# HGRN stage of a four-stage transformer kernel: gates of all chunks first, output gate in four banks, LayerNorm in pieces with its full rows on ScalarE

### What does this kernel compute?

```
x = x + hgrn(layernorm(x));  x = x + swiglu_ffn(layernorm(x))
x = x + attention(layernorm(x));  x = x + lora_mixture(layernorm(x))

def hgrn(x):
    i, f, g = x @ Wi.T, x @ Wf.T, x @ Wg.T          # 512 -> 512 each
    gate = sigmoid(f)
    i_in = silu(i) * (1 - gate)
    o_t  = gate_t * o_(t-1) + i_in_t                # along the sequence
    rms  = rsqrt(mean(g * g) + 1e-5)
    return (g * rms * g_norm_weight * (o * sigmoid(o))) @ Wo.T
```

### Which lines change?

TensorE takes the f and i projections of all chunks ahead of most g projections, and g has a bank for each chunk (4 to 7). In the first step g of chunks 0 and 1 keep their places, in the later steps g of chunk 0 comes first of all. The output projection goes slice by slice, and the matmuls of the mean square stand before slice 2. The LayerNorm of a batch's result moves from the end of its step into the next step (the last batch's stays), both LayerNorms are made in pieces between other work, and within this stage ScalarE writes their full rows. The last of the first step's weight chunks are split earlier. SyncE issues the load of one more FFN chunk ahead of the last flip. The loops over the middle steps are unrolled on TensorE, ScalarE and VectorE.

```diff
@@ SyncE
                 later_chunk(HGRN_CHUNKS + b, CH_BIG)
                 if b < B - 1:
                     flip_y(first_ln(b + 1), b + 1)
+                else:
+                    later_chunk(HGRN_CHUNKS + B, CH_BIG)
                 flip_y(second_ln(b), b)
-            with eng.Fori(HGRN_CHUNKS + B, FIRST_ATT_CHUNK) as k:
+            with eng.Fori(HGRN_CHUNKS + B + 1, FIRST_ATT_CHUNK) as k:
@@ TensorE, hgrn_step
-                for c in range(NC):
+                def forget(c):
...
+                def output_gate(c):
+                    need(pe, u_done, J + c - 3)
                     if c == 0:
                         need(pe, ms_out, b)
-                    project(4 + c % 2, W_G + c * CH_BIG, P, b).then_inc(g_ready, 1)
+                    project(4 + c, W_G + c * CH_BIG, P, b).then_inc(g_ready, 1)
+
+                if not first:
+                    output_gate(0)
+                forget(0)
+                inject_in(0)
+                if first:
+                    output_gate(0)
+                forget(1)
+                inject_in(1)
+                if first:
+                    output_gate(1)
+                for c in (2, 3):
+                    forget(c)
+                    inject_in(c)
+                for c in (2, 3) if first else (1, 2, 3):
+                    output_gate(c)
...
-                pe.wait_ge(u_lo, J + 2)
...
+                for chunk in range(NC):
                     pe.wait_ge(u_lo, J + chunk + 1)
+                    if chunk == 2:
+                        pe.wait_ge(gsum, 3 * b + 3)
+                        for t in range(NT):
+                            i = nc.tensor.matmul(bank[4][:, t:t + 1], g_sq[:, t * P:(t + 1) * P], ones[:, :], start=True, stop=True)
+                        i.then_inc(ms_ready, 1)
                     for t in range(NT):
...
+                        i = back(HGRN_BANKS[t], t, u_h, u_l, W_O, (chunk,), chunk == 0, chunk == 3)
@@ ScalarE
+            def ln_full_rows(n, b, blocks):
+
+                for t in blocks:
+                    if t >= 2:
+                        act.wait_ge(ln_lo, NT * n + t - 1)
+                    nc.scalar.activation(y_full[:, (t % 2) * D:(t % 2 + 1) * D], x[:, (b * NT + t) * D:(b * NT + t + 1) * D], ACT.Identity,
+                                         scale=rstd[:, t:t + 1], bias=shift[:, t:t + 1]).then_inc(ln_full, 1)
@@ ScalarE, hgrn_step
+                if not first:
+                    square_g(0)
+                gates(0)
+                if first:
+                    square_g(0)
+                    weights(2)
+                    weights(3)
+                else:
+                    ln_hi_part(second_ln(b - 1), b - 1, (0, 1))
+                    ln_full_rows(second_ln(b - 1), b - 1, (0, 1))
+                gates(1)
+                sig_state(0)
+                if not first:
+                    ln_hi_part(second_ln(b - 1), b - 1, (2, 3))
+                    ln_full_rows(second_ln(b - 1), b - 1, (2, 3))
+                if first:
+                    square_g(1)
+                    weights(4)
+                    weights(5)
+                gates(2)
+                sig_state(1)
+                hi_u(0)
+                gates(3)
+                if first:
+                    hi_u(1)
+                sig_state(2)
+                if not last:
+                    ln_hi_part(first_ln(b + 1), b + 1, (0, 1))
+                    ln_full_rows(first_ln(b + 1), b + 1, (0, 1))
+                if not first:
+                    square_g(1)
+                    hi_u(1)
+                if not last:
+                    ln_hi_part(first_ln(b + 1), b + 1, (2, 3))
+                    ln_full_rows(first_ln(b + 1), b + 1, (2, 3))
                 sig_state(3)
+                square_g(2)
+                hi_u(2)
+                square_g(3)
                 hi_u(3)
                 split_hi(b + HGRN_CHUNKS, SLOT1 + b * CH_BIG, CH_BIG)
-                ln_hi_part(second_ln(b), b)
+                if last:
+                    ln_hi_part(second_ln(b), b)
@@ VectorE, hgrn_step
+                if not first:
+                    ln_shift_row(n2)
+                scan(0)
+                if first:
+                    weights(2)
+                    weights(3)
+                else:
+                    ln_lo_block(n2, 0)
+                    ln_lo_block(n2, 1)
+                scan(1)
+                silu_state(0)
+                make_u(0)
+                if not first:
+                    ln_lo_block(n2, 2)
+                    ln_lo_block(n2, 3)
+                if first:
+                    weights(4)
+                    weights(5)
+                    dve.wait_ge(x_loaded[1], 16)
+                if not last:
+                    ln_stats(n1, b + 1)
+                scan(2)
+                lo_u(0)
+                silu_state(1)
+                if first:
+                    make_u(1)
+                if not last:
+                    ln_shift_row(n1)
+                if first:
+                    lo_u(1)
+                scan(3)
+                silu_state(2)
+                if not last:
+                    ln_lo_block(n1, 0)
+                if not first:
+                    make_u(1)
+                if not last:
+                    ln_lo_block(n1, 1)
+                if not first:
+                    lo_u(1)
+                make_u(2)
+                if not last:
+                    ln_lo_block(n1, 2)
+                silu_state(3)
+                lo_u(2)
                 make_u(3)
+                if not last:
+                    ln_lo_block(n1, 3)
                 lo_u(3)
@@ GpSimd, hgrn_step
-                for c in range(NC):
-                    mix(c)
-                    if c:
-                        add_square(c)
-                    if c == 1 and not (isinstance(b, int) and b == B - 1):
-                        power(first_ln(b + 1))
+                mix(0)
+                mix(1)
+                if first:
+                    add_square(1)
+                mix(2)
+                if not (isinstance(b, int) and b == B - 1):
+                    power(first_ln(b + 1))
+                mix(3)
+                for c in (2, 3) if first else (1, 2, 3):
+                    add_square(c)
@@ TensorE, ScalarE, VectorE, main program
-            with pe.Fori(1, B - 1) as b:
+            for b in range(1, B):
                 hgrn_step(b)
-            hgrn_step(B - 1)
```

More of the change, by code:

```diff
@@ L401, in hgrn_step, with inject_in @@
                     project(c % 2, W_F + c * CH_BIG, P, b).then_inc(f_ready, 1)
+                def inject_in(c):
                     need(pe, x_new, NT * (b - 1) + 3 + c if c < 2 else 0)
@@ L404, in hgrn_step @@
                     project(2 + c % 2, W_I + c * CH_BIG, P, b).then_inc(i_ready, 1)
-                    need(pe, u_done, J + c - 1)
+                def output_gate(c):
+                    need(pe, u_done, J + c - 3)
                     if c == 0:
                         need(pe, ms_out, b)
-                    project(4 + c % 2, W_G + c * CH_BIG, P, b).then_inc(g_ready, 1)
+                    project(4 + c, W_G + c * CH_BIG, P, b).then_inc(g_ready, 1)
+                if not first:
+                    output_gate(0)
@@ L412, in hgrn_step @@
[L412 to L421, removed]
@@ L422, in hgrn_step @@
-                i.then_inc(ms_ready, 1)
-                for chunk in (2, 3):
-                    pe.wait_ge(u_lo, J + chunk + 1)
-                    for t in range(NT):
-                        i = back(HGRN_BANKS[t], t, u_h, u_l, W_O, (chunk,), False, chunk == 3)
+                for chunk in range(NC):
+                    pe.wait_ge(u_lo, J + chunk + 1)
+                    if chunk == 2:
[3 more added lines that the diff above has]
+                        i.then_inc(ms_ready, 1)
+                    for t in range(NT):
+                        if chunk == 0 and t == 0:
+                            pe.wait_ge(fgate_done, J + 4)
+                        if chunk == 0 and t == 2:
+                            pe.wait_ge(injected, J + 4)
+                        i = back(HGRN_BANKS[t], t, u_h, u_l, W_O, (chunk,), chunk == 0, chunk == 3)
@@ L696, in square_g @@
                     act.wait_ge(g_ready, J + c + 1)
-                    nc.scalar.activation(g_sq[:, c * L:(c + 1) * L], bank[4 + c % 2][:, :], ACT.Square, scale=PROJ).then_inc(gsq_done, 1)
+                    nc.scalar.activation(g_sq[:, c * L:(c + 1) * L], bank[4 + c][:, :], ACT.Square, scale=PROJ).then_inc(gsq_done, 1)
                 def hi_u(c):
@@ L702, in hi_u @@
                     nc.scalar.activation(u_h[:, c * L:(c + 1) * L], u[:, s], ACT.Copy).then_inc(u_hi, 1)
-                for c in range(NC):
-                    gates(c)
-                    if c:
[L707 to L715, removed]
+                weights = lambda k: split_hi(k, k * CH_BIG, min(CH_BIG, U_HGRN - k * CH_BIG))
@@ L843, in _ @@
             hgrn_step(0)
-            with act.Fori(1, B - 1) as b:
```

(43 more changed lines are left out.)

### What did one profiled run look like?

The page is one execution under the profiler, slowest core; times in us unless marked ns, Lnnn a source line. Parts: engine busy times, 40 slices in busy tenths (PEclk is TensorE's granted clock), DMA queues, the critical chain, the costliest instruction groups (busy, mean ns, idle before and its releaser), DMA issues.

```text
span 1490.6 us, 25946 instructions
## 1 busy us (share of the span) xinstructions
PE 1409.7 (95%) x9088; PEld 748.3 (50%) x9088; DVE 858.7 (58%) x1501; ACT 561.3 (38%) x1159; POOL 524.4 (35%) x422
## 2 busy tenths in 40 slices
PE   5898997999999999999988999999999999987889
PEld 3343443444444444444455566666666666555544
DVE  5778763332332333454667666666666666777683
ACT  4344432222222221222255555545545545444210
POOL 1232220000000000000376776676666676655260
PEclk9999998999999999999999999999999999999999
DMA  7232212000001000022065665655565654665522
GB/s 242 50 78 67 49 29 59 37 21 21 21 23 40 21 21 18 24 60 70 19 126 105 117 114 100 114 117 107 103 115 102 111 95 105 110 121 99 100 62 85
DMA packets 312393, 114.70 MB, mean 77 GB/s; under 512 B 302464, under 2 KB 302464, under 8 KB 312320
## 3 DMA queue, kind: packets, MB, share of 16 engines
q1 hardware_dynamic: 312320, 113.66, 36.3%
HBM read 34.97 MB, written 4.19 MB: 26 GB/s over the span
## 4 chain that ended last, share of the span: by engine, by line
PE 77%; issue 8%; DVE 5%; POOL 5%; ACT 3%; DMA 1%; SPq 1%; ACTq 0%; POOLq 0%; DVEq 0%
PE bank L350 25%; PE bank L352 25%; PE bank L351 25%; POOL r_cos L1268 1%; POOL p_hl L1288 1%; ACT y_h L668 1%; PE bank L475 1%; ACT p_e L755 1%; DMA stage<-w_in 1%; POOL sig_i L1248 1%; POOL ao_hl L1294 1%; SPq L294 1%; DVE y_l L906 0%; POOL w_l L1274 0%; DVE sig_o L968 0%
## 5 line engine op out<-in xcount | busy, mean ns | idle before, releaser
L350 PE MATMUL bank<-yT_h,w_h 128*128 (+1 forms) x1040 | 398.5, 383 | 25.8 <-DVE u L971 11.5
L351 PE MATMUL bank<-yT_l,w_h 128*128 (+1 forms) x1040 | 398.1, 383 | 0.0
L352 PE MATMUL bank<-yT_h,w_l 128*128 (+1 forms) x1040 | 397.6, 382 | 0.0
L1288 POOL TENSOR_TENSOR p_hl<-p_e,p_hl 128x512 f16<-128x512 f32 (+1 forms) x128 | 176.9, 1403 | 165.1 <-ACT p_hl L764 164.9
L1240 POOL TENSOR_TENSOR rstd<-var,minus_half 128x4 f32<-128x4 f32 x16 | 18.0, 1128 | 533.3 <-DVE var L888 533.1
L350 PEld LDWEIGHTS bank<-yT_h,w_h 128*128 128x128 f16 (+1 forms) x1040 | 102.5, 99 | 149.3 <-issue 13.9
L934 DVE SCALAR_TENSOR_TENSOR x<-bank,x 128x512 f32 (+1 forms) x128 | 88.2, 690 | 144.0 <-PE bank L352 143.6
L352 PEld LDWEIGHTS bank<-yT_h,w_l 128*128 128x128 f16 (+1 forms) x1040 | 102.6, 99 | 123.8 <-issue 4.5
L1012 DVE SCALAR_TENSOR_TENSOR gated<-bank,silu_g 128x512 f32<-128x512 f32 x64 | 44.2, 690 | 206.6 <-PE bank L352 206.3
L351 PEld LDWEIGHTS bank<-yT_l,w_h 128*128 128x128 f16 (+1 forms) x1040 | 102.5, 99 | 112.6 <-issue 3.8
L755 ACT ACTIVATE p_e<-bank,sneg 128x512 f32<-128x512 f32 (+3 forms) x256 | 131.2, 524 | 67.7 <-DVE sneg L1050 67.5
(11 more groups left out here) (122 smaller groups left out, 2746.0 us busy)
## 6 DMA issues: line engine op xcount, KB each, us to landing
stage<-w_in SPq DMA_DIRECT2D x21, 768.0 KB, 4.3
stage<-w_in SPq DMA_DIRECT2D x20, 640.0 KB, 5.0
x<-x_in SPq DMA_DIRECT2D x3, 1024.0 KB, 9.4
out<-x SPq DMA_DIRECT2D x3, 1024.0 KB, 4.3
pT<-p_hl SPq DMA_TRANSPOSE x128, 3.7
x<-x_in SPq DMA_DIRECT2D x4, 256.0 KB, 3.9
aoT<-ao_hl SPq DMA_TRANSPOSE x64, 3.4
out<-x SPq DMA_DIRECT2D x4, 256.0 KB, 2.1
```

The lines of the kernel that those rows point to most:

```text
L350: nc.tensor.matmul(dst, ah, bh, start=first, stop=False)
L351: nc.tensor.matmul(dst, ah, bl, start=False, stop=False)
L352: return nc.tensor.matmul(dst, al, bh, start=False, stop=last)
L1288: nc.gpsimd.tensor_tensor(pair[:, :, 1, :], p_e[:, e + lo:e + hi].rearrange("p (k c) -> p k c", c=P), pair[:, :, 0, :], ALU.subtract).then ...
```

### How long did it take before?

| | |
|---|---|
| time, median of 3 runs | 1493.76 us (1492.76 to 1494.2) |
| profiled execution: its own time | 1492.4 us |
| its span | 1490.6 us |
| mean granted TensorE clock | 0.984 |
| TensorE matmul (PE) busy | 1409.7 us, 95% |
| VectorE (DVE) busy | 858.7 us, 58% |
| ScalarE (ACT) busy | 561.3 us, 38% |
| GpSimd (POOL) busy | 524.4 us, 35% |

### What was predicted before the run?

TensorE was taken to bound the HGRN stage and the kernel. The terms 9.4 + 11.5 + 3 - 9 gave 15 us saved, so 1478 us, in a range of 1469 to 1487.

### Faster or slower?

Change in run time: -0.61%.

The changed kernel takes 1484.91 us (median of 4 runs, 1481.85 to 1486.23) against 1493.55 us (4 runs of the kernel before): ratio 0.9939, 95% interval 0.9922 to 0.9957, 8.6 us less. Its profiled execution took 1486.23 us, with a span of 1484.4 us.

A forecast was written before the change was run, and what follows sets the result against it.

The forecast's parts named there:

- the moved load: Next FFN unit's first weight chunk, loaded ahead of the last LayerNorm's eight transposes: TensorE's 9.4 us wait for silu_g goes.
- The 11.5 us of waits for u: HGRN stage, output gate's banks: with four banks and the gates first, most of TensorE's 11.5 us goes.
- The new wait: ScalarE's rows ahead of the third square: about 3 us new TensorE idle in each of three steps, 9 us in all.
- The clock: TensorE's low-clock stretches at 30 to 60 and 210 to 240 us cost together 5 us; 3 counted as gained.

### Why was the prediction right in its outcome and wrong in two terms?

The forecast was 1478 us, in 1469 to 1487, faster; measured were 1484.9 us, inside the range, faster by 8.6 us where 15 were forecast.

**The main cause is the moved load.** SyncE issues the load of one FFN weight chunk ahead of eight transposes instead of behind them (at 206.17 us instead of 226.94). It was forecast to take away TensorE's 9.4 us wait behind ScalarE's weight split. With this load moved and nothing else, the kernel took 1482.2 us against 1494.0, 11.8 us less; with all of the change but this load it took 1497.7 us. This term was right, and a little small, because the stretch at low clock behind the wait went with it.

**The 11.5 us of waits for u: right.** They came from the output gate's two banks. With a bank for each chunk of the output gate, and the gates first, no projection waits any more for u to empty a bank.

**The new wait: right in its mechanism, too small in its size.** The forecast put 3 us in each of three steps, 9 us in all, from four LayerNorm rows that ScalarE writes ahead of the third square, at 0.74 us each. Measured were 13.0 us: 5.82, 3.71 and 3.46. The price of a row was right (0.70 to 0.76 us), and for the second and third step the term was nearly so. There the low part of the third u, at 1.74 us instead of 0.68 beside GpSimd's sum, ended the wait 0.55 us behind that sum, which the forecast did not have. The first step made most of the difference: there all eight rows of the next batch stand ahead of the third square without a square between them, from 49.83 to 55.47 us. That these eight rows make its wait longer than the others is read from the order and was not tested alone. When squares 2 and 3 and their u were taken ahead of the later rows, the wait at the mean square fell from 13.0 to 1.8 us, so the order does make it; but 7.6 us of waits for the rows' transposes arose at the next steps' heads, and the kernel took 1481.3 us, only 3.6 less. With the full rows put back on VectorE it took 1488.5 us, 3.6 more. Neither engine is full over the step, but both have what TensorE needs and the LayerNorm rows to do late in it, and there the wait moves rather than goes.

**The clock: wrong, and in its direction.** The forecast counted 3 us back from fewer stretches at low clock, of 5 that it took them to cost. The 5 were too many: its 0.207 us of a matmul at full clock came from a stretch whose 145 matmuls include the eight of the mean square, with one column each, which took only 0.95 us together. By 0.213 us there were 3.9 to win. But a wait that moves takes its clock with it: each of the three new waits, 3.5 to 5.8 us long, was followed by matmuls at the lower level (0.43 us each instead of 0.22). By the same 0.213 us, the loss from 30 us on rose from 3.9 to 6.2 us. Instead of 3 us won, 2.3 were lost.

The sum with what was measured: TensorE's waits behind the kernel's start came to 11.5 for u, 10.1 for silu_g, 1.7 for x and 0.8 for issue, 24.1 us; now they are 13.0. That gives 11.1 us, less 2.3 for the clock, 8.8 us, beside 8.6 measured in the medians. The agreement is closer than the evidence: in the two profiles the attention begins 10.0 us earlier (710.8 against 720.8 us), and 4.1 us of that are lost again between its last rotation and the first row of the mixture (56.6 us against 52.5), in code that the change does not touch. Why is open.

So the re-ordering, which is most of the diff, gains nothing by itself: it trades 11.5 us of waits for u, with some shorter ones, for 13.0 us of waits at the mean square and more low clock. With the change but without its load, the attention began at 720.5 us, against 720.8 before. That kernel was slower than the one before by 0.27% (interval 0.11 to 0.42); its profile puts that loss behind the attention's last rotation and not into this trade. The runs show that neither moving the squares nor moving the rows back ends the trade; whether some other split of the two LayerNorms would was not tried.

### What carries over to other kernels?

Look first for a load that stands in a queue behind transposes it has nothing to do with: here one load issued earlier was worth 11.8 us, and the whole re-ordering nothing that could be measured. When a wait is taken away by re-ordering, add up what each helper engine has to finish between its last input and the point where the busiest engine next waits for it; else the wait can turn up at that point, as here, and the low clock with it. And count a gain at the end of the stage as well as in the whole time: here the two differed by some 4 us.

### What did the runs show of the hardware?

TensorE's clock did not fall after every gap, nor by the length of the gap alone. Before the change TensorE was idle for 2.70 us ahead of 101.79 us, and the stretches stayed at 1.00:

```profile
98.00:102.00 4.00, 1.30 (x7) 0.41 (x5) 3.57 (x4) 0.23 (x1) 1.28 (x2) 1.00 0.50 102
102.00:106.00 4.00, 4.00 (x20) 1.85 (x19) 1.42 (x3) 2.98 (x6) 1.92 (x2) 1.00 0.42 84
```

The changed kernel's gap of 3.71 us before 110.68 us was followed by a clock of 0.50. But with the squares taken ahead of the rows, a gap of only 1.80 us before 59.94 us was followed by 0.66 between 60 and 64 us, with matmuls of 0.43 us each. What a matmul costs at either level is plain in the chain of the changed kernel after its third new wait:

```profile
162.25 0.43 PE bank L354
...
165.07 0.22 PE bank L354
```

The Trainium skill, "TensorE: Matmul & The Clock Gate", in its part on the clock gate, puts the start-to-start time of a 512-column matmul at 426.7 ns at 1.2 GHz and 215.7 ns at 2.4 GHz. The trace agrees, with 0.43 and 0.22 us.

Each of the last LayerNorm's eight transposes took SyncE's queue for 1.20 to 1.57 us in the kernel before. The unrelated load behind them was issued 11.5 us after the first of them.

On VectorE, the subtraction that makes the low part of a third u took 1.74 to 1.75 us in the changed kernel when GpSimd added up squares beside it, and 0.68 to 0.69 us for the chunks before and after it. With the full rows on VectorE, it was the product beside GpSimd's sum that took 1.75 us, and the low part took 0.68. That the one delays the other is the likely reading; no run separated them.
